# Top-k selection by counting passes: the arithmetic between two passes on GpSimd instead of ScalarE

**Profiler page.** The page is one execution under the profiler, slowest core; times in us unless marked ns, Lnnn a source line. Parts: engine busy times, 40 slices in busy tenths (PEclk is TensorE's granted clock), DMA queues, the critical chain, the costliest instruction groups (busy, mean ns, idle before and its releaser), DMA issues. The chain is left out here.

```text
span 2459.4 us, 28328 instructions
## 1 busy us (share of the span) xinstructions
PE 1888.0 (77%) x9164; PEld 712.3 (29%) x9164; DVE 1389.4 (56%) x3176; ACT 1550.7 (63%) x2876; POOL 590.8 (24%) x738
## 2 busy tenths in 40 slices
PE   3834677778888789995834777878888789995997
PEld 2511122222322223333511222222322223333333
DVE  4506688677788780004416687778788770005445
ACT  1318888777677845662328888677788836663443
POOL 2603333333334000002613343334334000000000
PEclk9965688898899999997965687898899999997998
DMA  2782001100200000002881002000200000002002
GB/s 67 130 145 30 15 3 22 29 3 3 36 11 1 1 1 18 1 1 68 156 131 18 14 5 28 21 3 3 38 9 1 1 2 18 1 1 87 0 1 69
DMA packets 77565, 73.19 MB, mean 30 GB/s; under 512 B 6960, under 2 KB 74800, under 8 KB 77408
## 3 DMA queue, kind: packets, MB, share of 16 engines
q1 hardware_dynamic: 77408, 71.29, 15.4%
HBM read 45.52 MB, written 25.17 MB: 29 GB/s over the span
## 5 line engine op out<-in xcount | busy, mean ns | idle before, releaser
L821 ACT ACTIVATE prob<-ring 128x1024 f32<-128x1024 f32 (+3 forms) x640 | 552.3, 891 | 366.8 <-PE ring L953 366.2
L677 DVE CUSTOM_DVE_ANT_0 work<-ring,work 128x1024 bf16<-128x1024 f32 (+7 forms) x768 | 667.0, 909 | 163.0 <-PE ring L1014 159.6
L952 PE MATMUL ring<-Q,K 99*128 99x512 bf16 (+3 forms) x1280 | 465.2, 372 | 79.4 <-ACT prob L821 32.9
L1014 PE MATMUL ring<-K,Q 96*128 96x512 bf16 (+3 forms) x1280 | 376.0, 387 | 144.8 <-DVE mx L677 45.9
L953 PE MATMUL ring<-maskT,hide 128*128 128x512 fp8e4 (+3 forms) x1280 | 461.3, 369 | 0.0
L786 POOL TENSOR_TENSOR sc<-sc,relu 128x512 f32<-128x512 f32 (+3 forms) x234 | 262.6, 1122 | 477.9 <-DVE relu L666 356.6
L966 PE MATMUL pO<-prob,V 128*32 128x512 f32 (+3 forms) x2560 | 315.6, 568 | 19.3 <-ACT prob L821 19.3
L896 ACT ACTIVATE unread<-sc,small 128x256 fp8e4<-128x256 f32 (+14 forms) x240 | 301.2, 1255 | 7.8
L952 PEld LDWEIGHTS ring<-Q,K 99*128 99x128 bf16 x1280 | 130.9, 103 | 368.8 <-ACT prob L821 159.2
L1014 PEld LDWEIGHTS ring<-K,Q 96*128 96x128 bf16 x1280 | 93.9, 101 | 486.0 <-DVE mx L677 188.6
L942 PE MATMUL ring<-kiT,qi_t 64*128 64x512 f32 (+3 forms) x624 | 190.1, 693 | 42.9 <-DMA qi_t<-qi_scratch 18.6
(11 more groups left out here) (163 smaller groups left out, 2197.7 us busy)
## 6 DMA issues: line engine op xcount, KB each, us to landing
qk_parts<-stage SPq DMA_DIRECT2D x16, 768.0 KB, 7.6
K<-qk_parts SPq DMA_DIRECT2D x48, 256.0 KB, 11.2
Q<-qk_parts SPq DMA_DIRECT2D x48, 256.0 KB, 10.9
xn<-x_dram SPq DMA_DIRECT2D x8, 512.0 KB, 6.4
qi_scratch<-qi SPq DMA_DIRECT2D x8, 512.0 KB, 9.2
xg<-x_dram SPq DMA_DIRECT2D x8, 512.0 KB, 3.9
x_scratch<-xg SPq DMA_DIRECT2D x8, 512.0 KB, 2.9
x<-x_scratch SPq DMA_DIRECT2D x8, 512.0 KB, 5.6
```

The costliest lines, as they stand in the source:

```text
L677: dve.tensor_tensor_reduce(out=junk[:, c % 2, 0:w], in0=view(key, w), in1=bias[:, k * PW:k * PW + w], scale=1.0, scalar=-3.0e38, op0=ALU.a ...
L821: act.activation(prob[:, (2 * n + p) % 4, :, c0:GW], ring[slot][:, :, c0:GW], ACT.Exp, scale=float(DK) ** -0.5).then_inc(taken["exp"], 1)
L952: pe.matmul(r[:, a, c0:GW], K99[:, h, j * P:(j + 1) * P], Q99[st.side(g)][:, h, c0:GW], start=True, stop=False)
L1014: mm = pe.matmul(r[:, c // 512, 0:cw], Q99[st.side(g)][0:KR, h, t * P:(t + 1) * P], K99[0:KR, h, k * PW + c:k * PW + c + cw], start=True, ...
```

**Old kernel.**

- time, median of 3 runs: 2449.01 us (2444.07 to 2453.35)
- profiled execution, span: 2459.4 us
- TensorE (PE) busy: 1888.0 us (77%)
- ScalarE (ACT) busy: 1550.7 us (63%), 2876 instructions
- VectorE (DVE) busy: 1389.4 us (56%)
- GpSimd (POOL) busy: 590.8 us (24%), 738 instructions

**Task.**

```python
dots = jnp.einsum('bthd,bsd->bths', qi, ki)
idx_scores = (jax.nn.relu(dots) * wi[:, :, :, None]).sum(axis=2)
masked_scores = jnp.where(causal[None], -jnp.inf, idx_scores)
_, top_idx = jax.lax.top_k(masked_scores, K)            # K = 128
allow = jnp.zeros((b, s, s), dtype=bool).at[...].set(True)   # at top_idx
scores = jnp.einsum('bthd,bshd->bhts', q, k) / jnp.sqrt(jnp.float32(DK))
scores = jnp.where(allow[:, None], scores, -jnp.inf)
attn = jax.nn.softmax(scores, axis=-1)                  # 16 heads of 16
out = jnp.einsum('bhts,bshd->bthd', attn, v).reshape(b, s, D)
```

**Patch.** GpSimd's new functions `halve` and `aim` do what ScalarE's `trial` did: the count of the last pass becomes a step to one side (`side`), the step moves the value searched (`v`), and a curve turns it into the next threshold (`at`, `minus_t`). The step is reckoned as 0 or 1 times its size, where Sign gave -1 or 1. ScalarE's pass waits for `aimed` instead of computing. GpSimd does the arithmetic after pass m at the place of that pass in the list of events, and waits there for the pass to end.

```diff
-                    pool.tensor_scalar(v[:, 0:1], exceeds[:, 0:1], 0.5, None, ALU.subtract).then_inc(ranged, 1)
+                    link(pool.tensor_scalar(v[:, 0:1], exceeds[:, 0:1], 0.5, None, ALU.subtract))
+                    aim()
+
+                def aim():
+
+                    link(pool.tensor_scalar(at[:], v[:], curve[:, 0:1], curve[:, 1:2], ALU.mult, ALU.add))
+                    pool.tensor_scalar(minus_t[:], at[:], v[:, 0:1], None, ALU.mult).then_inc(aimed, 1)
+
+                def halve(u, k):
+
+                    n = st.width(u)
+                    pool.wait_ge(counted, COUNTS * (nth(u) - 1) + 3 + k)
+                    link(pool.tensor_scalar(side[:], f[:, u % 2:u % 2 + 1], 2 * TOPK - 1 - n, 0.5 ** k, ALU.is_gt, ALU.mult))
+                    low = -0.5 ** (k + 1) if k < TRIALS else 0.0
+                    link(pool.tensor_scalar(v[:], side[:], v[:, 0:1], low, ALU.add, ALU.add))
+                    aim()
...
                 if st.tile(0):
                     set_range(0)
+                    for k in range(1, TRIALS + 1):
+                        halve(0, k)
                 for u in range(NT):
                     for e in st.plan[u]:
                         if e[0] == "d":
                             sum_heads(u + 2, *e[1:])
                         elif e == ("c", 2):
                             set_range(u + 1)
+                        elif e[0] == "c" and 3 <= e[1] < COUNTS - 1:
+                            halve(u + 1, e[1] - 2)
...
-                def trial(u, k):
-
-                    if k == 0:
-                        act.wait_ge(ranged, nth(u))
-                    else:
-                        link(act.activation(side[:], f[:, u % 2:u % 2 + 1], ACT.Sign, bias=minus_most[:, st.tile(u):st.tile(u) + 1]))
-                        link(act.activation(v[:], side[:], ACT.Identity, bias=v[:, 0:1], scale=0.5 ** (k + 1)))
-                    if k == TRIALS:
-                        link(act.activation(v[:], v[:], ACT.Identity, bias=last_half[:, 0:1]))
-                    link(act.activation(at[:], v[:], ACT.Identity, bias=curve[:, 1:2], scale=curve[:, 0:1]))
-                    link(act.activation(minus_t[:], at[:], ACT.Identity, scale=v[:, 0:1]))
-
                 def count(u, k):
...
                     if k >= 3:
-                        trial(u, k - 3)
+                        act.wait_ge(aimed, (TRIALS + 1) * (nth(u) - 1) + k - 2)
```

More of the change, by code:

```diff
@@ L62, in rank_tables @@
 def rank_tables():
-    row = np.concatenate([-STEP * np.arange(P), -STEP * P * np.arange(NT), np.arange(RANKS) + 1.0, P * np.arange(1, NT + 1) - 2 * TOPK + 1])
+    row = np.concatenate([-STEP * np.arange(P), -STEP * P * np.arange(NT), np.arange(RANKS) + 1.0])
     return np.ascontiguousarray(np.broadcast_to(row.astype(np.float32), (P, row.size)))
@@ L440, in attention @@
     key_step, block_step, ranks = tables[:, 0:P], tables[:, P:P + NT], tables[:, P + NT:P + NT + RANKS]
-    minus_most = tables[:, P + NT + RANKS:]
     st = Steps()
@@ L481, in attention @@
         at = columns(1)
-        last_half = columns(1)
         minus_t = columns(1)
@@ L513, in attention @@
         weighted = sem("weighted")
-        counted, ranged, pool_chain = sem("counted"), sem("ranged"), sem("pool_chain")
-        act_chain = sem("act_chain")
+        counted, pool_chain = sem("counted"), sem("pool_chain")
+        aimed = sem("aimed")
         consts_set, bad_done, long_way = sem("consts_set"), sem("bad_done"), sem("long_way")
@@ L716, in _ @@
                 dve.memset(zero_bias[:], ZERO).then_inc(consts_set, 1)
-                dve.memset(last_half[:], 0.5 ** (TRIALS + 1)).then_inc(consts_set, 1)
                 for e in st.dots(0) + st.dots(1):
@@ L879, in count @@
                         act.wait_ge(causal_done, nth(u))
-                        act.wait_ge(consts_set, 3)
+                        act.wait_ge(consts_set, 2)
                     if k == COUNTS - 1 and u >= 1:
@@ L1409, in attend_all @@
         woT = sb("woT", [P, KD, D], FP32)
-        tables = sb("tables", [P, P + NT + RANKS + NT], FP32)
+        tables = sb("tables", [P, P + NT + RANKS], FP32)
         qkD = [nc.dram_tensor(f"qk{c}_parts", (H * PARTS * DK, S), BF16, kind="Internal").ap() for c in range(2)]
```

**Forecast.** The prediction took ScalarE, VectorE and TensorE to hold each other up, each busy about 50 of 60 us. Returned VectorE waiting (-80 us) and late answers (+40 us) summed to -40 us, so about 2409 us, range 2335 to 2475.

**Outcome.** New time over old: 1.0568, so slower.

| | before | after |
|---|---|---|
| time, median | 2451.18 us (2444.07 to 2455.31, 4 runs) | 2594.25 us (2590.16 to 2597.31, 4 runs) |
| ratio, 95% interval | | 1.0568 [1.0529, 1.0606] |
| profiled execution, span | 2459.4 us | 2589.3 us |
| ScalarE busy | 1550.7 us | 1230.7 us |
| GpSimd busy | 590.8 us | 883.9 us |

The account below looks back on a forecast made before the run.

Parts of the forecast that it names:

- ScalarE loses about 324 us of work: In every trial, four small ScalarE instructions, 1.26 us together, were to leave ScalarE, 323.6 us in all.
- The chain from pass to pass stays about as long: Between two ScalarE passes, GpSimd's four operations were to take roughly 0.9 us plus links and hand-overs, against 1.26 us.
- Half of VectorE's 159.6 us of waiting for scores comes back: Before VectorE's maxima, half the 159.6 us wait, blamed on ScalarE's delay, was to be returned: -80 us.
- Late answers cost 40 us: In GpSimd's in-order queue, trials were to stand behind sums: 5 us for each of six early tiles, 10 us elsewhere.
- hide the chain in 24 of 30 tiles: From the second group on, the chain was to run beside exponentials between passes, covering about 259 us of ScalarE's time.
- The way to slower: Late answers behind sums in most tiles were to stall ScalarE's passes, for about 2505 us; slower had chance 0.23.

**Why the prediction was wrong.**

The forecast was 2409 us, 40 us less than before; the change made it 143 us more. The main cause of the 143 us: GpSimd works through one queue in order, and the arithmetic of a trial (the four one-column operations that make the next threshold) stood in it behind sums of index scores that it doesn't need. A pass of ScalarE (one count of the scores above a threshold) over 512 keys used to follow the last one 2.25 us later; where a sum stood in between, it came 6.57 us later. ScalarE waited 501 us for thresholds, against 266.5 us with the sums left out. Three measurements carry this. An extra addition in each of the 156 sums (144 us of GpSimd time) left the kernel before at a ratio of 0.9999 and made the changed kernel 105 us slower. With the sums left out of both kernels, the change made the time 12 us shorter instead of 143 us longer. And the place in GpSimd's line alone, with all the arithmetic kept on ScalarE, cost 62 us. The Trainium skill says the same of the queues: "ScalarE/VectorE/GpSimdE queues are strict FIFO" (PSUM — Partial Sum Buffer, section Engine vs sequencer instructions). The trace agrees: GpSimd took up a trial at 251.29 us whose pass had been read out at 247.08 us.

- *ScalarE loses about 324 us of work.* Right: busy time fell from 1550.7 to 1230.7 us.
- *The chain from pass to pass stays about as long (four operations of about 0.23 us, links, two hand-overs).* Nearly right. The four took 0.23, 0.31, 0.34 and 0.29 us, 1.16 us against 0.9, and pass to pass took 2.45 us against 2.25 with GpSimd free. With the sums left out of both kernels, three early stretches (a stretch is the time from one tile's mask copy to the next), which have no exponentials to hide the chain, went from 73.9 to 77.8 us, 1.3 us each.
- *Half of VectorE's 159.6 us of waiting for scores comes back, -80 us.* This step failed. That ScalarE was as busy as the other two engines in a stretch did not mean that it held them up: TensorE's score products waited only 66.8 us for ScalarE's exponentials in the kernel before (33.9 us ahead of the maxima, 32.9 us ahead of the exponentials). With the sums left out of both kernels, moving the arithmetic to GpSimd lowered that wait from 64.1 to 36.6 us, VectorE's from 157.2 to 142.3 us and the time by 12 us; ScalarE's exponentials waited 109 us longer for TensorE instead. In the changed kernel itself hiding the arithmetic paid clearly in two stretches of a batch: that of tile 14, which has no sums (65.7 to 56.3 us), and that of tile 12 (77.8 to 73.8 us).
- *Late answers cost 40 us: 5 us in each of six early tiles, 10 us elsewhere.* This is the step that turned the sign. The mechanism was named, its size was off. Three early stretches lost 21.6 us, 7.2 us each, and a batch has four tiles without exponentials, not three, because a tile's passes run one tile ahead. The stretches of tiles 4 to 13, charged 5 us per batch, lost 45.6 us in the first batch and 43.5 us in the second, and that is a loss after all that hiding gave back. Two terms were too small. What stands ahead of a trial was priced at 1.12 us, the mean of one addition, but the longest sums are two additions and two table operations, 5.1 us in the trace (246.13 to 251.20 us). And exponentials were to hide the chain in 24 of 30 tiles; with the sums left out they hid it nearly everywhere in the 14 tiles from the ninth of a batch on (ScalarE waited at 21 of 112 passes), and hardly in the 16 before (121 of 128). While ScalarE stands at a pass its exponentials stand too: TensorE's wait for them ahead of the maxima's scores rose from 33.9 to 98.2 us, and VectorE's for those scores from 159.6 to 212.1 us.
- *The way to slower, about 2505 us, by answers late in most tiles.* It was the mechanism that happened, with waits at 190 of 240 passes, and it went 89 us further.

What stays open: how the 155 us between -12 and +143 us divide exactly into waiting for a running sum and waiting for a sum's input. Moving each sum behind the trial that follows it took away all of GpSimd's waiting for a sum's input between passes, about 76 us, and gave back 41 us, next to nothing of it in the three early stretches of a batch (95.2 us, against 95.5 us). That points to sums at work for the greater part of the rest. A GpSimd order in which no sum is ever ahead of a ready trial was not tried.

Other readings were ruled out by the trace: VectorE was not slowed by GpSimd (its maxima took 909 ns on average before and after), and it did not wait for GpSimd to free the buffers of the weighted scores (48.6 of 48.9 us of idle time before those instructions were for TensorE). Nor did trials delay the sums until a tile's scores came too late: ScalarE's first passes waited 30.1 us for GpSimd's scores before and 30.4 us after, at the starts of the two batches alone. TensorE's granted clock, a mean over stretches at either of its two levels, was 0.868 in the trace before and 0.845 after, but TensorE's busy time rose by 6.3 us only (1888.0 to 1894.3 us).

**What to carry to other kernels.**

A free engine is not a free place in line: before a serial chain moves to an engine with 24% busy time, look at what stands ahead of it in that engine's order, and add the longest such item (5.1 us here, not the mean of 1.12 us) to each step of the chain that can meet one. Work that costs nothing while nobody waits behind it turns into latency once somebody does: 144 us more of it were free before the change and cost 105 us after it. And several engines at about 84% in a stretch don't show which of them paces the others: look at what the others wait for, which here was 66.8 us of TensorE's waiting for exponentials and not VectorE's 159.6 us for scores.

**What the runs showed of the hardware beside this.**

A one-column operation costs about the same on both engines: 0.288, 0.294, 0.294 and 0.386 us on ScalarE for the four of a trial, 0.228, 0.305, 0.338 and 0.292 us on GpSimd. A hand-over between the two took about 0.1 us each way (readout over at 256.11 us, GpSimd at 256.19 us; GpSimd over at 257.64 us, pass at 257.74 us). From the first of the four to the pass behind them it was 1.40 us on ScalarE (232.16 to 233.56 us) and 1.55 us with GpSimd (251.29 to 252.84 us). So moving this short chain between these engines was nearly neutral by itself, and its place in line decided.
